# Two graph and expert layers on one core: who adds the normalised rows, when a scatter is waited for, and how one-hots are compared

## The chip, the cores and the metric

The kernel runs on one core of a Trainium2 chip. The metric is the device time of one execution in microseconds; of the kernel before there are three runs, with a median of 5243.22 us (5239.85 to 5244.68). One further execution was profiled. Engines are named as in the profile: PE is TensorE, ACT ScalarE, DVE VectorE, POOL GpSimd, SP SyncE.

## The reference

Two layers work on x (6250 nodes of 256 values) with 200000 edges sorted by destination. Each step normalises its input and adds its result:

```
x = x + gnn0(layernorm(x))   # ft = content @ W; e = leaky_relu(s_src[src] + s_dst[dst]); softmax over each
                             # node's edges; h = segment_sum(ft[src] * a); returns h + layernorm(x)
x = x + ffn0(layernorm(x))   # 8 experts, top 2 by softmax gates: gelu(x @ W1 + b1) @ W2 + b2
x = x + gnn1(layernorm(x))   # relu(x @ W + segment_sum((x @ M)[src], dst))
x = x + ffn1(layernorm(x))   # 8 experts, all of them, two hidden layers with batch norm and relu
```

So the first step adds the normalised row itself too: x becomes x + layernorm(x) + h.

## The kernel before

Nodes stand in 49 tiles of 128; `c.res` holds x in SBUF as [128, 49, 256] float32 for the whole run. Where a stage goes over groups, a group is 7 tiles, and there are 7. The stages run one after another with a barrier between them, and each engine has its own program in each stage; their order against each other is set by semaphores alone, written out by hand.

*prepare* (to 54 us) loads the edges and x, turns the edge lists (TensorE transposes, ScalarE copies) and works out per tile which units of 512 edges touch it. VectorE begins with `edge_f`, the conversion of the edges to float32 (L382). GpSimd clears tables and ends with an affine_select (L253).

*project* (55 to 175 us). Per group VectorE normalises (`normalise`, L455): seven bn_stats, seven bn_aggr, ScalarE's square root (`deviate`), a reciprocal, seven tensor_scalar that write xn (L472). TensorE transposes xn, ScalarE copies the transposes out, TensorE multiplies by W, VectorE copies the product to `rows`, SP stores it. GpSimd first clears `c.acc` (L536, [128, 49, 260] float32), then adds each group's xn to `c.res` (L540) and raises `blended`; in groups 1 to 4 it also gathers a piece of the run lists. `normal(g)` waits for the blending of group g-2, since xn has two buffers. ScalarE runs `deviate(g + 1)` after tile 3 of group g.

*attention* (175 to 2191 us) gathers the source rows of the edges by indirect DMAs of GpSimd (L809) and sums them by one-hot matmuls. Its `nodes` and `weight` tiles lie in PSUM.

*combine* (2191 to 2390 us) normalises again, chooses two experts per node and scatters each row twice into `slot_rows` by its slot (L1422, 14 indirect DMAs a group). Rows to scatter stand in three buffers, `slotted[g % 3]`. GpSimd waits for the indices (`to_ready`) and the copy of group g, issues 14 DMAs, waits until all have landed, and raises `slotted_free`. ScalarE's `second_norm(g)` (L1385) and VectorE's `choose(g)` wait for `slotted_free` at g-2. TensorE goes turn(g), count_before(g-1), route(g); turn(g) transposes what second_norm(g) wrote; count_before(g-1) yields the positions from which VectorE's place(g-1) makes the indices (L1498). VectorE then adds the attention sums of group g+1 to c.res (L1440). When all are placed, SP writes a zero pad behind each expert's rows (L1332).

*experts_gelu* and *collect* (2390 to 2942 us) run the chosen experts and fetch their results.

*sums_and_experts* (2942 us to the end). GpSimd gathers the source rows of a unit of 512 edges by four indirect DMAs (L2005) into one of 8 slots, SP counts them as landed, VectorE makes the unit's four 128x128 one-hots in bf16 by one comparison of `nodes` (float32, SBUF) with the destinations in `c.dst_all` (float32, SBUF) (L2293), TensorE multiplies (L2055, L2056) and frees the slot. A tile has some nine units; between the sums of two tiles TensorE runs a quarter of the experts' matmuls for four tiles that are summed. All engines loop over tiles in one order.

## Time and profile before

| | us |
|---|---|
| median of three runs | 5243.22 |
| the profiled execution | 5246.98 |
| its span, first to last instruction | 5245.3 |
| PE busy | 3922.4 (75%) |
| POOL busy | 3476.9 (66%) |
| DVE busy | 2228.3 (42%) |
| ACT busy | 1569.2 (30%) |
| granted TensorE clock, mean | 0.876 |

Busy time is what instructions took; issue and semaphore work is not in it. A row of a group names the line of the kernel, the engine, what is written from what, the count, and then busy us, the mean ns of one, and how long the engine sat idle ahead of them and until whom. In a timeline a row is one instruction, or several alike (x7), with its start and length in us.

### The profile page before, as it was taken

What the parts mean: (1) busy time and instruction counts of PE and PEld (TensorE: products, weight loads), DVE (VectorE), ACT (ScalarE), POOL (GpSimd) and SP (SyncE); (2) the same over time, 40 slices, a digit from 0 to 9 for tenths busy, and PEclk for the clock granted to TensorE, in tenths of its full rate; (3) what the DMA queues carried; (4) which work ended last, traced back from release to release, by engine and by line L of the source; (5) the groups of instructions that cost most, each with busy time, mean ns of one, the idle gap of its engine ahead of it and who ended that gap; (6) DMA issues with size and microseconds to landing.
All of it is one profiled execution on the core that took longest, in us unless ns stands there. A gap on an engine that the chain in (4) does not pass through costs nothing. (4 is left out here: it accounts for less than half of the span.)

```text
span 5245.3 us, 89406 instructions
## 1 busy us (share of the span) xinstructions
PE 3922.4 (75%) x17956; PEld 2580.5 (49%) x17957; DVE 2228.3 (42%) x5797; ACT 1569.2 (30%) x4250; POOL 3476.9 (66%) x3602
## 2 busy tenths in 40 slices
PE   5566666777777777646996459999988897786877
PEld 3444455555555555434664325555554454453535
DVE  5555555666666666651224323332322332231222
ACT  1233344444445454432333301221111121110102
POOL 3577777777777777362222477777777777777774
PEclk9778888888899999857998779999999998897978
DMA  3344444443444443132324755555555555555554
GB/s 107 97 107 107 107 107 107 107 107 107 107 107 107 107 106 100 48 114 96 96 88 152 234 159 159 160 162 162 160 160 161 156 163 162 155 159 162 157 158 110
DMA packets 382052, 680.26 MB, mean 130 GB/s; under 512 B 166642, under 2 KB 234337, under 8 KB 381867
## 3 DMA queue, kind: packets, MB, share of 16 engines
q0 software_dynamic: 201792, 597.03, 40.9%
q1 hardware_dynamic: 144562, 49.93, 4.1%
q10 hardware_dynamic: 35641, 32.63, 2.0%
q8 instruction: 25, 0.41, 0.0%
q14 instruction: 32, 0.26, 0.0%
HBM read 616.15 MB, written 62.36 MB: 129 GB/s over the span
## 5 line engine op out<-in xcount | busy, mean ns | idle before, releaser
L2005 POOL DMA_INDIRECT sums_and_experts_rows<-rows_sums,sums_and_experts_idx x1760 | 1715.7, 975 | 602.3 <-issue 563.5
L809 POOL DMA_INDIRECT attend_bounded_rows<-rows_attention,attend_bounded_idx x1568 | 1483.0, 946 | 517.7 <-issue 465.8
L2055 PE MATMUL sums_and_experts_accp<-sums_and_experts_rows,sums_and_experts_oh 128*128 x1752 | 679.3, 426 | 389.2 <-SPq L2022 334.9
L912 PE MATMUL attend_bounded_accp<-attend_bounded_msg,attend_bounded_oh 128*128 128x260 f32 x1952 | 642.7, 486 | 284.2 <-DVE attend_bounded_msg L1026 283.9
L912 PEld LDWEIGHTS attend_bounded_accp<-attend_bounded_msg,attend_bounded_oh 128*128 128x128 f32 x1952 | 450.9, 242 | 463.3 <-issue 205.3
L912 PE MATMUL attend_bounded_accp<-ttend_bounded_msg_second,attend_bounded_oh 128*128 128x260 f32 x1952 | 609.3, 439 | 71.1 <-DVE ttend_bounded_msg_second L1026 71.0
L2195 ACT ACTIVATE sums_and_experts_hid<-sums_and_experts_up,all_aff 128x512 f32<-128x512 f32 (+1 forms) x416 | 311.4, 752 | 1066.7 <-PE sums_and_experts_up L2096 564.6
L2056 PE MATMUL sums_and_experts_accp<-sums_and_experts_rows,sums_and_experts_oh 128*128 x1752 | 526.9, 301 | 0.0
L2055 PEld LDWEIGHTS sums_and_experts_accp<-sums_and_experts_rows,sums_and_experts_oh 128*128 x1752 | 184.0, 105 | 684.2 <-issue 553.1
L912 PEld LDWEIGHTS attend_bounded_accp<-ttend_bounded_msg_second,attend_bounded_oh 128*128 128x128 f32 x1952 | 365.4, 208 | 132.9 <-DVE ttend_bounded_msg_second L1026 95.2
L2293 DVE TENSOR_TENSOR sums_and_experts_oh<-sums_and_experts_nodes,all_dst_all 128x512 f32 x438 | 303.5, 693 | 211.7 <-PE sums_and_experts_accp L2056 146.1
L2304 DVE COPY sums_and_experts_both<-sums_and_experts_accp 128x256 f32<-128x256 f32 x49 | 20.8, 425 | 868.9 <-PE sums_and_experts_accp L2063 868.9
L2124 PE MATMUL sums_and_experts_yp<-sums_and_experts_wos,sums_and_experts_hid 128*128 128x256 f32 x1568 | 370.7, 391 | 15.9 <-ACT sums_and_experts_hid L2195 11.7
L858 ACT ACTIVATE attend_bounded_msg<-attend_bounded_rows,attend_bounded_msg 128x64 f32 x976 | 259.6, 337 | 365.5 <-DVE attend_bounded_weight L1024 362.0
L2096 PE MATMUL sums_and_experts_up<-sums_and_experts_xt,sums_and_experts_w1s 128*128 128x512 f32 (+1 forms) x832 | 359.5, 576 | 10.8 <-ACT sums_and_experts_xt L2204 10.8
L2107 PE MATMUL sums_and_experts_up<-sums_and_experts_hid,sums_and_experts_w2s 128*128 128x512 f32 (+1 forms) x832 | 356.1, 571 | 0.0
L2124 PEld LDWEIGHTS sums_and_experts_yp<-sums_and_experts_wos,sums_and_experts_hid 128*128 128x128 f32 x1568 | 303.4, 196 | 98.8 <-issue 48.9
L1003 DVE TENSOR_TENSOR attend_bounded_oh<-attend_bounded_nodes,attend_bounded_dl 128x512 f32<-128x512 f32 x488 | 313.1, 683 | 27.2 <-PE attend_bounded_accp L912 26.7
L1612 POOL DMA_INDIRECT results<-experts_gelu_y,experts_gelu_to x108 | 104.7, 969 | 324.3 <-DVE experts_gelu_y L1734 324.3
L2367 DVE SCALAR_TENSOR_TENSOR all_res<-sums_and_experts_yp,sums_and_experts_gates,all_res 128x256 f32 (+1 forms) x392 | 170.2, 479 | 326.1 <-PE sums_and_experts_yp L2124 324.2
L902 PE MATMUL attend_bounded_fe<-attend_bounded_fb,attend_bounded_oht 128*128 128x24 bf16 x1952 | 119.0, 177 | 230.7 <-ACT attend_bounded_oht L870 228.5
L994 DVE TENSOR_SCALAR attend_bounded_dl<-all_dst_all,all_base 128x8 f32 x245 | 63.1, 257 | 484.2 <-issue 484.2
(300 smaller groups left out, 5076.6 us busy)
## 6 DMA issues: line engine op xcount, KB each, us to landing
sums_and_experts_rows<-rows_sums,sums_and_experts_idx POOLq DMA_INDIRECT x1760, 3.1
attend_bounded_rows<-rows_attention,attend_bounded_idx POOLq DMA_INDIRECT x1568
experts_gelu_rows<-slot_rows SPq DMA_DIRECT2D x28, 516.0 KB, 3.8
collect_y<-results POOLq DMA_DIRECT2D x14, 896.0 KB, 7.0
rows_sums<-collect_thirds SPq DMA_DIRECT2D x7, 1344.0 KB, 5.2
sums_and_experts_own<-turned_rows ACTq DMA_DIRECT2D x53, 128.0 KB, 2.9
rows_attention<-project_rows SPq DMA_DIRECT2D x7, 910.0 KB, 4.5
turned_rows<-collect_xt SPq DMA_DIRECT2D x7, 896.0 KB, 4.2
```

Of the source, the lines that this page charges most:

```text
L809: pool.indirect_dma_start(rows[:, u, k, :], None, tab, bass.IndirectOffsetOnAxis(ap=idx[u][:, k:k + 1], axis=0)).then_inc(gathered[u], 16)
L858: last = act.activation(msg[p][h][:, KV:KV + 1, n, 0:HD], rows[:, ds(u, 1), h * HK + KV, n * HD:(n + 1) * HD], ACT.Copy, scale=msg[p][h][: ...
L912: return pe.matmul(accp[p][:, 0:H * A], oh[p][h][:, k, :], msg[p][h][:, k, :, :].rearrange("p h a -> p (h a)"), start=(h == 0 and k == 0), ...
L1003: dve.tensor_tensor(oh[p][h][:, :, :], spread(nodes[:, :].unsqueeze(1), [P, HK, P]), spread(dl[p][:, h * HK:(h + 1) * HK].unsqueeze(2), [P ...
L2005: pool.indirect_dma_start(rows[k][:, u, :], None, tab, bass.IndirectOffsetOnAxis(ap=idx[:, u, k:k + 1], axis=0)).then_inc(gathered[u][k % ...
L2055: pe.matmul(acc[:, :], mine, rows[k][:, ds(slot, 1), 0:2 * D].rearrange("p a d -> p (a d)"), start=False, stop=False)
L2056: last = pe.matmul(acc[:, 0:D], mine, rows[k][:, ds(slot, 1), 2 * D:].rearrange("p a d -> p (a d)"), start=False, stop=False)
L2096: last = pe.matmul(up[hc][:, 0:n], w1s[:, e, k, hc * P:(hc + 1) * P], xt[:, k, 0:n], start=(k == 0), stop=(k == KC - 1))
L2107: last = pe.matmul(up[2 + hc][:, 0:n], w2s[:, e, k, hc * P:(hc + 1) * P], hid[0][:, k, 0:n], start=(k == 0), stop=(k == KC - 1))
L2124: last = pe.matmul(yp[j // 2][:, (j % 2) * D:(j % 2 + 1) * D], hid[1][:, hc, j * P:(j + 1) * P], wos[:, e, hc, :], start=(hc == 0), stop=( ...
L2195: act.activation(hid[layer][:, hc, 0:n], up[2 * layer + hc][:, 0:n], ACT.Relu, scale=c.aff[:, layer, 0, e * HC + hc:e * HC + hc + 1], bias ...
L2293: dve.tensor_tensor(oh[:, ds(slot, 1), :, :].rearrange("p a k n -> p (a k) n"), spread(nodes[i % 2][:, :].unsqueeze(1), [P, UK, P]), sprea ...
```

## The change

In the preparation GpSimd clears `c.acc` at its end; the projection does so no longer. In the projection x + (x - mean) / sd is written as x * (1 + 1/sd) - mean / sd: VectorE makes the two factors per row (`grown`, `less_mean`), and ScalarE applies them in place, one activation per tile, behind the copy of that tile's transpose; GpSimd's addition is gone, and `blended` counts tiles. In combine the scatters count on two semaphores by parity, and GpSimd waits for group g-1 only after it has issued group g; `slotted_free` is raised then, and once more at the end. In the sums the one comparison of two tensors per unit becomes four comparisons of `nodes` with one column of `c.dst_all` as a pointer scalar.

```diff
--- before.py
+++ after.py
@@ -252,6 +252,7 @@
 
             pool.affine_select(out=c.sel[:, :, :], in_=c.sel[:, :, :], compare_op=ALU.not_equal, fill=1.0,
                                base=0, pattern=[[-1, H], [0, P]], channel_multiplier=1).then_inc(consts, 1)
+            pool.memset(c.acc[:, :, :], 0.0)
 
         @block.sync
         def _(sp):
@@ -453,7 +454,7 @@
                   (units_st, 16 * UNIT_PARTS)])
 
 
-def normalise(c, dve, ch, g, stats, mv, sd, rstd, xn, var_ready, sd_ready, nth):
+def normalise(c, dve, ch, g, stats, mv, sd, rstd, xn, grown, less_mean, var_ready, sd_ready, nth):
 
 
     z = c.z
@@ -468,6 +469,8 @@
     dve.wait_ge(sd_ready, after(nth))
     ch.link(dve.reciprocal(rstd[:, :], sd[:, :]))
     dve.wait_ge(var_ready, after(nth))
+    dve.tensor_scalar(grown[:, :], rstd[:, :], 1.0, None, ALU.add)
+    dve.scalar_tensor_tensor(less_mean[:, :], mv[:, :, 0], -1.0, rstd[:, :], ALU.mult, ALU.mult)
     for j in range(z.G):
         last = dve.tensor_scalar(xn[:, j, 0:z.D], c.res[:, ds(g * z.G + j, 1), :].rearrange("p a d -> p (a d)"),
                                  mv[:, j, 0:1], rstd[:, j:j + 1], ALU.subtract, ALU.mult)
@@ -509,6 +512,8 @@
         entry = c.sb(ctx, "entry", [P, 1])
         inside = c.sb(ctx, "inside", [P, z.T])
         shift = c.sb(ctx, "shift", [P, 1])
+        grown = [c.sb(ctx, f"grown{m}", [P, G]) for m in range(2)]
+        less_mean = [c.sb(ctx, f"less_mean{m}", [P, G]) for m in range(2)]
         blended = s("blended")
         list_step, list_ready, list_held = (c.sem(c.ctx, n) for n in ("list_step", "list_ready", "list_held"))
         list_moved = c.pool_dma_sem(c.ctx, "list_moved")
@@ -533,11 +538,7 @@
                     pool.wait_ge(list_moved, i * 32 + 32)
                     alone(c, pool)
 
-            pool.memset(c.acc[:, :, :], 0.0)
             for g in range(z.NG):
-                pool.wait_ge(xn_ready, after(g + 1))
-                group = c.res[:, g * G:(g + 1) * G, :]
-                pool.tensor_tensor(group, group, xn[g % 2][:, :, 0:z.D], ALU.add).then_inc(blended, 1)
                 if 1 <= g <= 4:
                     lists(g - 1)
 
@@ -548,8 +549,8 @@
             def normal(g):
                 ch.begin(g)
                 dve.wait_ge(turned, after(max(g - 1, 0) * G))
-                dve.wait_ge(blended, after(max(g - 1, 0)))
-                normalise(c, dve, ch, g, stats[g % 2], mv[g % 2], sd[g % 2], rstd[g % 2], xn[g % 2], var_ready, sd_ready, g + 1).then_inc(xn_ready, 1)
+                dve.wait_ge(blended, after(max(g - 1, 0) * G))
+                normalise(c, dve, ch, g, stats[g % 2], mv[g % 2], sd[g % 2], rstd[g % 2], xn[g % 2], grown[g % 2], less_mean[g % 2], var_ready, sd_ready, g + 1).then_inc(xn_ready, 1)
                 ch.end()
 
             before, behind, less = (c.listed[:, n, :] for n in range(3))
@@ -597,6 +598,10 @@
 
                         act.wait_ge(ft_ready, after(g * G))
                     act.activation(xt[:, j, :, :], tp[j % 2][:, :, :], ACT.Copy).then_inc(xt_ready, 1)
+                    if j == 0:
+                        act.wait_ge(xn_ready, after(g + 1))
+                    row = c.res[:, g * G + j, :]
+                    act.activation(row, row, ACT.Identity, scale=grown[g % 2][:, j:j + 1], bias=less_mean[g % 2][:, j:j + 1]).then_inc(blended, 1)
                     if j == G // 2 and g + 1 < z.NG:
                         deviate(g + 1)
 
@@ -629,8 +634,8 @@
                              rows[g % 2][:, :, z.D:]).then_inc(stored[g % 2], 16)
             for n in range(2):
                 sp.wait_ge(stored[n], after((z.NG + 1 - n) // 2 * 32))
-        c.retire([(dve_step, 2 * z.NG)] + [(sem, z.NG) for sem in (var_ready, sd_ready, xn_ready, blended)]
-                 + [(sem, z.T) for sem in (turned, xt_ready, ft_ready, rows_ready)] + [(stored[n], (z.NG + 1 - n) // 2 * 32) for n in range(2)])
+        c.retire([(dve_step, 2 * z.NG)] + [(sem, z.NG) for sem in (var_ready, sd_ready, xn_ready)]
+                 + [(sem, z.T) for sem in (turned, xt_ready, ft_ready, rows_ready, blended)] + [(stored[n], (z.NG + 1 - n) // 2 * 32) for n in range(2)])
 
 
 
@@ -1313,7 +1318,7 @@
         (w_in, dve_step, var_ready, sd_ready, scale_ready, xm_ready, added, turned, xt_ready,
          lg_ready, lg_used, e_ready, either_ready, pos_ready, pos_used, to_ready, copied, slotted_free,
          pad_zero, pad_ready, counted, padded) = (c.sem(c.ctx if n in lasting else ctx, n) for n in names)
-        scattered = c.pool_dma_sem(ctx, "scattered")
+        scattered = [c.pool_dma_sem(ctx, f"scattered{n}") for n in range(2)]
         block = c.block(ctx)
         NW = 2
 
@@ -1420,9 +1425,12 @@
                 for j in range(G):
                     for m in range(2):
                         pool.indirect_dma_start(slot_rows, bass.IndirectOffsetOnAxis(ap=to[g % 3][:, j, m:m + 1], axis=0),
-                                                slotted[g % 3][m][:, j, :], None).then_inc(scattered, 16)
-                pool.wait_ge(scattered, (g + 1) * (G * 2 * 16))
-                pool.sem_inc(slotted_free, 1)
+                                                slotted[g % 3][m][:, j, :], None).then_inc(scattered[g % 2], 16)
+                if g > 0:
+                    pool.wait_ge(scattered[(g - 1) % 2], ((g - 1) // 2 + 1) * (G * 2 * 16))
+                    pool.sem_inc(slotted_free, 1)
+            pool.wait_ge(scattered[(NG - 1) % 2], ((NG - 1) // 2 + 1) * (G * 2 * 16))
+            pool.sem_inc(slotted_free, 1)
 
         @block.vector
         def _(dve):
@@ -2290,9 +2298,10 @@
                     slot = q & (SL - 1)
                     dve.wait_ge(rows_free, past(rows_free, q + 1))
                     alone(c, dve)
-                    dve.tensor_tensor(oh[:, ds(slot, 1), :, :].rearrange("p a k n -> p (a k) n"),
-                                      spread(nodes[i % 2][:, :].unsqueeze(1), [P, UK, P]),
-                                      spread(c.dst_all[:, ds(e * UK, UK)].unsqueeze(2), [P, UK, P]), ALU.is_equal).then_inc(onehot_ready, 1)
+                    for k in range(UK):
+                        last = dve.tensor_scalar(oh[:, ds(slot, 1), k, :].rearrange("p a n -> p (a n)"), nodes[i % 2][:, :],
+                                                 c.dst_all[:, ds(e * UK + k, 1)], None, ALU.is_equal)
+                    last.then_inc(onehot_ready, 1)
                     dve.reg_add(r, r, 1)
 
             def finish(n, i, b):
```

## Rows read from the trace of the kernel before

**Rows 1.** The windows by stage: length, busy us and instructions per engine, granted clock, DMA.

```profile
55.00:175.00 120.00, 76.10 (x294) 55.61 (x294) 75.75 (x232) 18.18 (x56) 45.53 (x20) 0.87 0.24 74
...
2191.00:2390.00 199.00, 73.88 (x539) 67.62 (x539) 101.97 (x317) 67.77 (x110) 107.80 (x99) 0.50 0.29 87
...
2942.00:5246.00 2304.00, 1875.92 (x7422) 1082.56 (x7422) 624.14 (x1314) 368.94 (x506) 1715.66 (x1760) 0.90 0.58 159
```

**Rows 2.** The page's costliest groups: busy us, mean ns, idle before and its releaser.

```profile
L2005 POOL DMA_INDIRECT sums_and_experts_rows<-rows_sums,sums_and_experts_idx x1760 | 1715.7, 975 | 602.3 <-issue 563.5 <-PE sums_and_experts_accp L2056 36.3 <-DMA sums_and_experts_idx<-src_runs 2.4
...
L2293 DVE TENSOR_TENSOR sums_and_experts_oh<-sums_and_experts_nodes,all_dst_all 128x512 f32 x438 | 303.5, 693 | 211.7 <-PE sums_and_experts_accp L2056 146.1 <-DVE sums_and_experts_nodes L2282 34.7 <-issue 5.4
```

**Rows 3.** The gathers of the last stage by line: ns min/median/max; idle us, times.

```profile
L2005 POOL DMA_INDIRECT sums_and_experts_rows<-rows_sums,sums_and_experts_idx x1760: 942/946/1462, 2946.9 to 5211.3; - x196
...
  PE sums_and_experts_accp L2056: 36.3, 74
```

**Rows 4.** The timeline in the last stage: start us, us, engine, line.

```profile
3499.55 0.69 DVE L2293 TENSOR_TENSOR sums_and_experts_oh<-sums_and_experts_nodes,all_dst_all 128x512 f32 x1
...
3499.80 1.27 POOL L2005 DMA_INDIRECT sums_and_experts_rows<-rows_sums,sums_and_experts_idx  x1 [0.30 <-issue]
```

**Rows 5.** The timeline in the attention stage.

```profile
2142.31 0.95 DVE L1026 TENSOR_TENSOR attend_bounded_msg<-attend_bounded_rows,attend_bounded_weight 128x768 f32<-128x768 f32 x1
...
2142.81 0.95 POOL L809 DMA_INDIRECT attend_bounded_rows<-rows_attention,attend_bounded_idx  x1 [0.30 <-issue]
```

**Rows 6.** Operations with a pointer scalar: timeline, one line's view, a group.

```profile
3237.92 1.39 DVE L2332 TENSOR_SCALAR sums_and_experts_xn<-all_res,sums_and_experts_mv,sums_and_experts_rstd 128x256 f32<-128x256 f32 x4 [0.29 <-DVE sums_and_experts_rstd L2326]
...
3238.38 1.09 POOL L2005 DMA_INDIRECT sums_and_experts_rows<-rows_sums,sums_and_experts_idx  x1 [0.30 <-issue]
...
L2282 DVE TENSOR_SCALAR sums_and_experts_nodes<-all_iota,all_base x49: 285/286/495, 2944.1 to 4928.1; 128x128 f32<-128x128 f32 x49
...
L1728 DVE TENSOR_SCALAR experts_gelu_offset<-experts_gelu_b2s,experts_gelu_gate 128x256 f32 x108 | 30.8, 349 | 4.4 <-issue 4.4
```

**Rows 7.** The timeline where the preparation, the projection and combine begin.

```profile
8.35 0.64 POOL L253 TENSOR_SCALAR_AFFINE_SELECT all_sel<-all_sel 128x512 f32<-128x512 f32 x1
...
13.42 2.36 DVE L382 CAST prepare_edge_f<-prepare_edge_i 128x2048 f32<-128x2048 int32 x2 [13.30 <-DMA prepare_edge_i<-in_dst]
...
54.60 10.72 POOL L536 MEMSET all_acc<- 128x12740 f32 x1 [45.61 <-POOLq L134]
...
59.22 8.18 DVE L472 TENSOR_SCALAR project_xn<-all_res,project_mv,project_rstd 128x256 f32<-128x256 f32 x7
...
2191.52 0.96 POOL L1415 MEMSET combine_attention_pad<- 128x1032 f32 x1 [34.48 <-POOLq L134]
...
2191.56 0.94 DVE L1502 COPY bine_attention_filled_to<-all_home 128x8 f32<-128x8 f32 x1 [4.75 <-PEq L134]
```

**Rows 8.** The projection: the timeline, and the group of its normalising.

```profile
118.28 0.30 ACT L590 ACTIVATE project_sd<-project_mv,all_eps 128x7 f32<-128x7 f32 x1 [1.70 <-DVE project_mv L466]
...
118.84 2.35 DVE L472 TENSOR_SCALAR project_xn<-all_res,project_mv,project_rstd 128x256 f32<-128x256 f32 x7
...
L472 DVE TENSOR_SCALAR project_xn<-all_res,project_mv,project_rstd 128x256 f32<-128x256 f32 x49 | 28.2, 644 | 0.3
```

**Rows 9.** Combine: the group of its scatters, and the timeline.

```profile
L1422 POOL DMA_INDIRECT slot_rows<-ombine_attention_slotted,combine_attention_to x98 | 106.8, 1090 | 80.1 <-issue 30.7 <-DVE combine_attention_to L1498 30.5 <-DMA slot_rows<-ombine_attention_slotted,combine_attention_to 18.9
...
2222.96 2.72 POOL L1422 DMA_INDIRECT slot_rows<-ombine_attention_slotted,combine_attention_to  x1 [30.48 <-DVE combine_attention_to L1498]
...
2314.20 3.55 ACT L1385 ACTIVATE ombine_attention_slotted<-all_res,combine_attention_shift,combine_attention_rstd 128x256 f32<-128x256 f32 x7 [6.69 <-POOLq L1425]
...
2321.78 0.18 DVE L1498 CAST combine_attention_to<-combine_attention_to_f 128x14 int32<-128x14 f32 x1
...
2336.19 14.66 SPq L1332 DMA_DIRECT2D slot_rows<-combine_attention_pad  x8
...
2361.87 0.97 POOL L1422 DMA_INDIRECT slot_rows<-ombine_attention_slotted,combine_attention_to  x1 [8.25 <-DMA slot_rows<-ombine_attention_slotted,combine_attention_to]
```

## Prediction

> **What bounds the kernel now.** I read the page first, then the windows by stage, then the groups of the gathers, then the timeline at single instructions. The profiled execution took 5246.98 us (span 5245.3); the median of the runs shown is 5243.22. The sums work against the former, and I move the result by the same -3.8 us.
>
> The last stage, sums and experts, takes 2304 of the span's 5245 us, and VectorE is busy in 624 of them [rows 1]. What bounds it is GpSimd issuing gathers: 1760 of them, 0.975 us mean, each behind about 0.30 us of issue [rows 2, 4]. It waited for TensorE only 36.3 us, 14.1 of them once near the end [rows 3]. 1760 x (0.946 + 0.305) = 2202, plus that wait, plus what lengthens single gathers: 1715.7 - 1760 x 0.946 = 50.7 us [rows 2, 3].
>
> Where these 50.7 come from: the one-hot comparison (L2293) starts at 3499.55 and lasts 0.69; the gather that starts while it runs, at 3499.80, takes 1.27 us instead of 0.95. 3499.55 + 0.69 - 0.13 = 3500.11, less 3499.80 is 0.31: the gather waits until about 0.13 us before the comparison's end, then does its 0.95 [rows 4]. In the attention stage VectorE's tensor by tensor work costs the gathers nothing: a 0.95 us multiply from 2142.31 runs while the gather of 2142.81 starts, and that takes 0.95 [rows 5]. The code says what differs: there one input (weight, and nodes for its one-hots) lies in PSUM; at L2293 both inputs lie in SBUF. So a vector operation that uses both of its SBUF reads holds GpSimd at the start of a gather. Of the 50.7 us I put 48 on the 438 comparisons, the rest on the 49 of L2310.
>
> In combine GpSimd is the bound too: 98 scatters, 106.8 us busy, 80.1 idle, of which 30.5 ahead of the first and 91 x 0.30 issue; 22 us are left for six waits between groups [rows 9].
>
> **Part 1, one-hots by scalar.** 438 operations of 0.693 us go, 1752 come. A 128x128 compare-like operation with a pointer scalar takes 0.286; four 256-wide ones in a row cost 30.8 / 108 = 0.285 each where one takes 0.348 [rows 6], so a 128-wide one costs 0.285 - (0.348 - 0.286) = 0.22 and a unit about 0.95 us: VectorE gets 0.25 x 438 = 110 us more work. It is idle 1680 us of this stage [rows 1], one-hots are made up to eight units ahead, and by the code TensorE has three expert steps before it when VectorE turns to a new block, so I cost this at nothing; without that cover it would be up to 110.
>
> Does the new form still hold GpSimd? From 128 to 256 columns the time grows by 0.062 us [rows 6], 0.48 ns a column, twice as quick as the 0.693 of 512 columns allows for, so it reads its one input through both ports. And it holds: the gather at 3238.38, begun under the second of four such operations, took 1.09 [rows 6]. But it got away after that one, though two more followed at once. So the hold is per instruction: about 0.1 us for a 128-wide one, against 0.53 for the old. Had the starts no common rhythm, the old form would cost (0.53 x 0.27) / 1.25 = 0.11 us a unit (48 / 438 is that), the new 4 x (0.1 x 0.05) / 1.25 = 0.02. The ends: no hold at all, -48; every old collision turned into one of 0.1 us (half of the 438 units), -48 + 24 = -24. I take 12 left: -36. TensorE has little slack in places, and I give back 2 for it: -34. With the TensorE slack worse than that, the lower end of the gain is 15.
>
> The Trainium skill, page "SBUF — State Buffer", section "SBUF: two separate sides", has the stricter rule: whichever of VectorE's two-port operation and GpSimd's comes first keeps the shared pair for the whole instruction, the other fully blocks, and descriptors can't be written meanwhile. [...]
>
> **Part 2, combine waits a group late.** What goes: the landing waits. But the slot count is now raised for group g-1 only when group g has been issued. ScalarE's second normalisation of group h needs count h-2, which now comes after the scatters of group h-2 instead of after the landing of h-3. And TensorE counts the slots of group h-1 only behind the transposes of group h, which read that normalisation. So the indices of group h-1 need the issue of group h-2 to be finished, and GpSimd has nothing else to do. The length of that loop is in the trace: ScalarE starts at 2314.20, the indices are written at 2321.78 + 0.18 [rows 9], 7.8 us, and with both handovers the gap is 8.2 us. It stands ahead of groups 2, 3, 4 and 5 (h from 3 to 6); before, ScalarE waited on this count too (6.69 us at 2314.20), but beside running scatters [rows 9].
> The sum: four gaps of 8.2 instead of some 2.8, +21.5; the other two, 2.5 and 8.25 [rows 9], become 0.3, -10.1. The first scatter behind a fresh index write always meets VectorE's next two-input addition of 2.03 us: at the first group it took 2.72 instead of 0.97 [rows 9]. A group is 14 x 0.97 + 13 x 0.30 = 17.5 us and its holds (4.2 in group 0 as before, then 1.6, 3.2, 3.2, 1.9 and none): 14 in all instead of 106.8 - 98 x 0.97 = 11.7, +2.5. So the groups end at 2244.7, 2264, 2293, 2322, 2350, 2375.5 and 2393.3, the last 13.9 late. The last index write hangs from ScalarE's start for group 6, which moves from 2314.2 to 2349.9, and with it the pad writes: they started at 2336.2 and held a landing until 2361.6 [rows 9], 25.4 us, so now from 2372 until 2397, against 2381.7 for everything landed before (2379.4 and a landing). Together +15.5. Bounds: +9 (holds rarer, pads free) and +20.
>
> **Part 3, memset moved.** 10.72 us in the projection, from 54.60; VectorE's first normalising operation is caught under it, the seven take 8.18 instead of 2.35 [rows 7, 8]: -5.8. In the preparation GpSimd ends at 8.99, so the memset covers 9.0 to 19.7. At 13.42 VectorE converts the edges [rows 7], 2048 columns in 1.18 us each, so both ports. A copy of 8 columns, issued at 2191.56 under a 0.96 us memset, took 0.94 [rows 7]: a GpSimd memset holds such copies to its end. So edge_f comes 6.3 us late, and the transposes, copies and run lists of the preparation all hang from it: +6.3. Net +0.5; the ends are -5.8 (not caught) and +6.3.
>
> **Part 4, node rows grown on ScalarE.** What goes: GpSimd's seven additions, which catch VectorE's normalising of later groups as the memset does that of the first: 28.2 us for 49 operations, where seven free ones take 2.35, so 11.7 too many, 5.8 by the memset and 5.9 by these [rows 7, 8]. What comes: 49 activations; seven such in combine take 3.55 us, 0.51 each [rows 9]. ScalarE idles most of this stage, but its order matters: the deviation of the next group stands behind four tiles. ScalarE now waits there 1.70 us for VectorE [rows 8]; four activations are 2.0, so +0.35 a group, and two small vector operations, below the 0.286 of rows 6, +0.25 together: six periods, +3.8. In the last group the transposes follow ScalarE tile by tile, each 0.51 later less the little that they hid: +3. TensorE's longest pauses go with the held operations; its granted clock was 0.87 in this stage over 76 us of work [rows 1], so at most 10 us lie there, and I take a quarter, -2.5. Sum 3.8 + 3 - 5.9 - 2.5 = -1.6 (-8 to +7).
>
> **Sum.** -34 + 15.5 + 0.5 - 1.6 = -19.6: profiled execution 5227.5, median 5223.7.
>
> **The rivals.**
> A (slower): the four comparisons, issued 0.2 us apart, keep GpSimd out until the last is done. For: a queue of ready operations is just what the one GpSimd waits for comes against. Against: rows 6. Price: a hold of 0.77 instead of 0.53 us, 48 x (0.77 / 0.53)^2 = 101, +53 instead of -34: +67, 5310. It decides as soon as more than a third of the collisions last through all four.
> B: combine's loop is short or covered, and the waits go as the words of the change say: -22 for all six, less 7 that the pads keep, -15 instead of +15.5: 5193. For: the landing waits are real. Against: the order of the queues just read, with the handover of 7.8 us in the trace.
> C: GpSimd's saved time isn't TensorE's to use. TensorE is busy 1876 of 2304 us [rows 1] and GpSimd waited for it 74 times; if the catching up after each expert part is too slow, or late one-hots hold it, only 12 us come through: +2.5, 5246.
> D: each of the four comparisons stretches a gather by its whole length wherever it falls, 438 x (0.95 - 0.11) = +368 instead of -34: 5626. Against: the gather of 3238.38 [rows 6]. [...]
>
> **How the numbers follow.** Forecast 0.66, A 0.10, B 0.09, C 0.14, D 0.01. What a measurement can tell from no change is 0.2%, 10.5 us. The forecast's own range is 5205 to 5242 (-38 to -1), of which 0.06 is within 0.2%. Faster: 0.60 + 0.09 + 0.02 of C = 0.71; same 0.06 + 0.10 of C = 0.16; slower A, D and 0.02 of C = 0.13. The range reaches down into B and up over C: 5198 to 5250.
>
> **What would show it.** The gathers' mean falls from 0.975 to about 0.953 and their count of long ones (up to 1.46) goes; the last stage shortens by 34. GpSimd's scatters show four gaps of about 8 us and combine ends 15 late. The edge conversion's first instruction takes 7.5 us; the first normalising seven 2.4. Wrong it would be with gathers above 1.0 us in the mean (A), scatters without gaps (B), or TensorE waits at the gathers' side growing by tens of us (C).

## The result and the profile after

The changed kernel takes 5173.76 us (median of four runs, 5171.44 to 5176.77), the kernel before 5242.49 in the same series (5239.85 to 5244.68): a ratio of 0.9869, 95% interval 0.9852 to 0.9887. That is 69 us saved. I had predicted 5224, with a range down to 5198, so the direction was right and the size was not: most of the miss lies in combine, where I had forecast a loss.

The profiled execution's span went from 5245.3 to 5171.6 us. Cut at marks that both traces have, the 73.7 us lie here:

| stretch | before | after | difference | forecast |
|---|---|---|---|---|
| start to the projection's first statistics | 55.50 | 61.50 | +6.0 | +6.3 |
| to its first product with W | 16.05 | 11.14 | -4.9 | -5.8 |
| first to last product | 95.97 | 87.44 | -8.5 | -1.6 |
| to attention's first gather | 14.07 | 14.07 | 0 | 0 |
| from there to combine's start | 2009.93 | 2010.23 | +0.3 | 0 |
| combine's start to its last scatter | 187.88 | 166.60 | -21.3 | +13.9 (+15.5 with the pads) |
| to the sums' first gather | 567.54 | 567.04 | -0.5 | 0 |
| the sums' first to last gather | 2265.35 | 2220.68 | -44.7 | -34 |
| rest | 33.0 | 32.9 | -0.1 | 0 |

The windows of the changed kernel over the projection, combine and the sums (length, busy us and instructions of PE, PEld, DVE, ACT and POOL, granted clock, DMA share, GB/s); they answer to [rows 1]:

```profile
61.10:174.10 113.00, 74.36 (x294) 53.14 (x294) 67.12 (x254) 41.30 (x106) 7.19 (x12) 0.88 0.30 81
...
2184.40:2351.00 166.60, 73.89 (x539) 67.61 (x539) 102.03 (x317) 67.78 (x110) 106.56 (x99) 0.50 0.32 103
...
2918.00:5172.00 2254.00, 1854.38 (x7333) 1079.72 (x7420) 715.29 (x2620) 369.29 (x506) 1669.36 (x1760) 0.91 0.59 163
```

TensorE does the same work as before (some of its 7422 records are missing from the second trace). GpSimd's busy time in the sums is 46 us smaller and VectorE's 91 us larger, and the stage is shorter by what GpSimd lost.

The costliest groups of the changed kernel (busy us, mean ns of one, idle before and its releasers), in answer to [rows 2, 3] and to the scatters of [rows 9]:

```profile
L2013 POOL DMA_INDIRECT sums_and_experts_rows<-rows_sums,sums_and_experts_idx x1760 | 1669.4, 948 | 604.0 <-issue 557.0 <-PE sums_and_experts_accp L2064 44.0 <-DMA sums_and_experts_idx<-src_runs 3.0
...
L1427 POOL DMA_INDIRECT slot_rows<-ombine_attention_slotted,combine_attention_to x98 | 105.6, 1078 | 60.0 <-DVE combine_attention_to L1506 30.5 <-issue 29.5
...
L2302 DVE TENSOR_SCALAR sums_and_experts_oh<-sums_and_experts_nodes,all_dst_all 128x128 f32 x1752 | 397.8, 308 | 224.4 <-issue 123.3 <-PE sums_and_experts_accp L2064 69.0 <-DVE sums_and_experts_nodes L2290 31.9
```

The gathers' mean fell from 0.975 to 0.948 us, which is as good as undisturbed (0.946). Their idle time rose by only 1.7 us. The scatters of combine wait for nothing any more but the first indices (30.5) and 29.5 us of issue: there is no gap of 8 us, the wait for landed data of 18.9 us is gone, and nothing took its place.

The preparation, the projection and combine in the changed kernel's timeline (start us, us, engine, line), in answer to [rows 7, 9]:

```profile
8.93 10.71 POOL L255 MEMSET all_acc<- 128x12740 f32 x1
...
14.35 7.50 DVE L383 CAST prepare_edge_f<-prepare_edge_i 128x2048 f32<-128x2048 int32 x2 [14.23 <-DMA prepare_edge_i<-in_dst]
...
65.37 2.35 DVE L475 TENSOR_SCALAR project_xn<-all_res,project_mv,project_rstd 128x256 f32<-128x256 f32 x7
...
2236.53 0.97 POOL L1427 DMA_INDIRECT slot_rows<-ombine_attention_slotted,combine_attention_to  x1 [0.31 <-issue]
2237.51 0.25 ACT L1402 ACTIVATE combine_attention_lg<-combine_attention_lg 128x56 f32<-128x56 f32 x1
2237.80 2.34 POOL L1427 DMA_INDIRECT slot_rows<-ombine_attention_slotted,combine_attention_to  x1 [0.30 <-issue]
2240.45 1.08 POOL L1427 DMA_INDIRECT slot_rows<-ombine_attention_slotted,combine_attention_to  x1 [0.30 <-issue]
2241.60 3.55 ACT L1390 ACTIVATE ombine_attention_slotted<-all_res,combine_attention_shift,combine_attention_rstd 128x256 f32<-128x256 f32 x7 [3.85 <-POOLq L1431]
2241.84 0.99 POOL L1427 DMA_INDIRECT slot_rows<-ombine_attention_slotted,combine_attention_to  x1 [0.30 <-issue]
```

In the first rows the edge conversion, two instructions, takes 7.50 us instead of 2.36, and its first ends 1.1 us behind the memset's end. It also starts 0.93 us later than in the kernel before (14.35 against 13.42), because the edges landed later; over the ten traces they landed between 13.07 and 14.46 us, with and without the memset, so this part is not the change's.

The last five rows hold the answer to combine. Group 1's fourteen scatters start at 2237.80. By the code GpSimd counts group 0's rows as free (L1431) only behind those fourteen. Yet ScalarE is released by that very line at 2241.60, when two of the fourteen have been done. "POOLq" in the row is GpSimd's own program, as against the engine POOL: the program had put all fourteen into the engine's queue and had gone on, and the count is raised by the program.

### The profile page after: what moved, and what is told of

The parts are those of the page before. It is cut to its first block and busy times, and to the rows that moved or that the text cites. A ratio compares the mean times of both kernels' runs of the same rounds, so it can differ in the third digit from the quotient of the medians.

```text
span 5171.6 us, 91523 instructions
## 1 busy us (share of the span) xinstructions
PE 3887.3 (75%) x17867; PEld 2565.9 (50%) x17957; DVE 2315.1 (45%) x7125; ACT 1591.5 (31%) x4299; POOL 3401.3 (66%) x3595
## 5 line engine op out<-in xcount | busy, mean ns | idle before, releaser
L2013 POOL DMA_INDIRECT sums_and_experts_rows<-rows_sums,sums_and_experts_idx x1760 | 1669.4, 948 | 604.0 <-issue 557.0
L2063 PE MATMUL sums_and_experts_accp<-sums_and_experts_rows,sums_and_experts_oh 128*128 x1709 | 651.8, 420 | 294.1 <-SPq L2030 238.6
L2064 PE MATMUL sums_and_experts_accp<-sums_and_experts_rows,sums_and_experts_oh 128*128 x1752 | 521.4, 298 | 69.3 <-SPq L2030 65.7
L2302 DVE TENSOR_SCALAR sums_and_experts_oh<-sums_and_experts_nodes,all_dst_all 128x128 f32 x1752 | 397.8, 308 | 224.4 <-issue 123.3
```

Of the source, the lines that this page charges most:

```text
L2013: pool.indirect_dma_start(rows[k][:, u, :], None, tab, bass.IndirectOffsetOnAxis(ap=idx[:, u, k:k + 1], axis=0)).then_inc(gathered[u][k % ...
L2063: pe.matmul(acc[:, :], mine, rows[k][:, ds(slot, 1), 0:2 * D].rearrange("p a d -> p (a d)"), start=False, stop=False)
L2064: last = pe.matmul(acc[:, 0:D], mine, rows[k][:, ds(slot, 1), 2 * D:].rearrange("p a d -> p (a d)"), start=False, stop=False)
L2302: last = dve.tensor_scalar(oh[:, ds(slot, 1), k, :].rearrange("p a n -> p (a n)"), nodes[i % 2][:, :], c.dst_all[:, ds(e * UK + k, 1)], No ...
```

## Experiments

**The parts one by one.** Each part of the change alone on the kernel before, to see whether the parts add up and where each stands. The one-hots:

```diff
-                    dve.tensor_tensor(oh[:, ds(slot, 1), :, :]..., spread(nodes...), spread(c.dst_all...), ALU.is_equal)
+                    for k in range(UK):
+                        last = dve.tensor_scalar(oh[:, ds(slot, 1), k, :]..., nodes[i % 2][:, :],
+                                                 c.dst_all[:, ds(e * UK + k, 1)], None, ALU.is_equal)
```

> The kernel before with the scalar one-hots alone. Of the whole change's trace: gathers of the last stage 1715.7 -> 1669.4 us busy, first gather to last 2265.4 -> 2220.7. Theory S (the hold goes): 5242.5 - 45 = 5197.5, gathers' busy time near 1670, the four comparisons lengthening gathers by under 5 us in all. My prediction's term: -34, 5208. Rival U (the last stage is shorter only because TensorE or the clock profits from the other parts): under -25, above 5217.

Measured: 5197.94 us against 5244.7, ratio 0.991 (0.9895 to 0.9925), so 47 us. First gather to last 2222.6 us, gathers 1668.7 us busy, and the comparisons lengthened them by 3.2 us in all. Theory S holds, U falls.

Combine's late wait alone (the two semaphores and the last raise, as in the change, are left out here):

```diff
-                pool.wait_ge(scattered, (g + 1) * (G * 2 * 16))
-                pool.sem_inc(slotted_free, 1)
+                if g > 0:
+                    pool.wait_ge(scattered[(g - 1) % 2], ((g - 1) // 2 + 1) * (G * 2 * 16))
+                    pool.sem_inc(slotted_free, 1)
```

> The kernel before with combine's late wait alone. Theory Q (GpSimd's own program runs up to 12 scatters ahead of the engine, so it raises the count when two scatters of the next group are done): no gap between groups over 0.4 us, 166.6 us from the stage's start to the last scatter instead of 187.9, so 5242.5 - 21 = 5221. My prediction's term: +15.5, 5258, with four gaps of 8 us.

Measured: 5226.23 us (5212.66 to 5236.78), ratio 0.9959 (0.9945 to 0.9973): 21 us by the ratio. Combine takes 169.7 us to its last scatter instead of 187.9 and has no gap over 0.31 us between groups; the 3 us more than in the whole change are longer scatters (108.7 us busy). The profiled execution was the slowest of the five, 5236.78 us: its sums took 9 us more than those of the kernel before, so what the part is worth is read from combine's stage. Theory Q holds; my term is off by its sign.

The projection's and the preparation's part alone (the rest of the diff):

> The kernel before with the projection's and the preparation's part alone. From the two traces: preparation +6.0, from the first statistics to the first product -4.9, the six periods and the last group -8.5, so -7.4: 5235. My prediction's terms: +0.5 - 1.6 = -1.1, 5241.4. Theory K (TensorE's granted clock fell in the two groups in which VectorE's normalising was held 6.0 and 4.4 us, and their products then took 14.9 and 13.1 us instead of 9.1): all products of groups 2 to 4 take about 9.1 us. Rival: the jumps come from the lists' transfers, and remain.

Measured: 5239.88 us, ratio 0.9994 (0.9985 to 1.0003). By the runs that is between 8 us less and 2 us more, which can't tell the 7.4 us less of the two traces from the 1.1 of my prediction; the trace has the same stretches as the whole change to about 1 us (statistics from 61.38, first gather of attention at 173.01). The three ratios multiply to 0.9863, the whole change has 0.9869, so the parts add up.

What gained in the projection is seen in a kernel that still has the old one. The timeline of the kernel with the one-hots alone, from the normalising of group 3 on, and under it the window of its slow products, then two stretches by the granted clock (groups are counted from 0):

```profile
97.68 2.35 DVE L472 TENSOR_SCALAR project_xn<-all_res,project_mv,project_rstd 128x256 f32<-128x256 f32 x7
98.02 3.62 PE L616 MATMUL project_ft<-all_wall,project_xt 128*128 128x264 f32 x8
...
100.78 3.95 POOL L540 TENSOR_TENSOR all_res<-all_res,project_xn 128x1792 f32<-128x1792 f32 x1 [4.66 <-DMA src_runs<-project_list_rows]
101.01 3.74 DVE L570 TENSOR_TENSOR project_shift<-project_shift,project_entry 128x1 f32<-128x1 f32 x1
...
105.43 0.77 DVE L584 COPY project_rows<-project_ft 128x264 f32<-128x264 f32 x2 [0.34 <-DVE project_entry L572]
106.01 7.46 PE L616 MATMUL project_ft<-all_wall,project_xt 128*128 128x264 f32 x20 [4.38 <-DVE project_rows L584]
108.15 0.43 DVE L584 COPY project_rows<-project_ft 128x264 f32<-128x264 f32 x1 [1.94 <-PE project_ft L616]
109.91 0.43 DVE L584 COPY project_rows<-project_ft 128x264 f32<-128x264 f32 x1 [1.33 <-PE project_ft L616]
```

```profile
106.00:113.50 7.50, 7.49 (x22) 5.95 (x23) 1.94 (x5) 0.00 (x0) 2.16 (x3) 0.62 0.23 72
...
104.80:111.60 6.80, 5.59 (x13) 4.38 (x14) 1.85 (x6) 0.00 (x0) 1.79 (x3) 0.50 0.18 52
111.70:118.40 6.70, 4.42 (x25) 3.18 (x25) 5.17 (x21) 2.46 (x8) 3.97 (x1) 1.00 0.55 167
```

GpSimd's addition waited for a list's transfer, so it fell on VectorE's later work: a one-column addition takes 3.74 us under it. The product copies stand behind that, both product buffers are full, and TensorE stands still for 4.38 us. In this pause its granted clock falls to the lower level, 1.2 GHz: it is 0.50 from 104.8 to 111.6 us and 1.00 behind that, 0.62 over the slow products. The copies of the next products come 1.76 us apart (108.15, 109.91), where at the upper level they come 0.89 apart. In the kernel before it is the normalising that is caught, once for 6.00 and once for 4.35 us instead of 2.35, and its two groups take 19.4 and 17.6 us. The same place in the changed kernel, by the windows:

```profile
101.00:114.60 13.60, 10.53 (x43) 7.50 (x43) 9.63 (x39) 5.64 (x16) 1.77 (x3) 0.88 0.40 115
114.60:128.30 13.70, 10.62 (x45) 7.61 (x43) 9.75 (x40) 5.75 (x16) 1.75 (x3) 0.87 0.36 109
```

Each of these groups now takes 13.7 us at a clock of 0.87, so the lower level still has a part of it, and a smaller one. The products of a long group take 13 to 15.5 us. Such groups stand in all three traces with GpSimd's addition (the kernel before, one-hots alone, combine alone), and in none of the seven without it, where the products of groups 2 to 4 take 9.1. The lists' transfers are in all ten, so the rival falls. Theory K holds in its main point: the pause and the longer stretch at the lower clock go with the addition. Its cause in detail (how much is the pause, how much the clock) isn't separated.

**Who raises the count.** The changed kernel, with one edit: the count is raised by an instruction of the engine, which queues behind the scatters (`mark` is a tile of its own, and the last raise, left out here, is edited alike).

```diff
                 if g > 0:
                     pool.wait_ge(scattered[(g - 1) % 2], ((g - 1) // 2 + 1) * (G * 2 * 16))
-                    pool.sem_inc(slotted_free, 1)
+                    pool.memset(mark[:, g - 1:g], 0.0).then_inc(slotted_free, 1)
```

> The changed kernel, but the count of free rows is raised by a one-column memset of GpSimd, which stands in the engine's queue behind the fourteen scatters, and no longer by GpSimd's own program. Theory Q: this is what my prediction had assumed. ScalarE's normalisation of group h then starts only when the scatters of group h-2 have run, so four gaps of about 8.2 us appear ahead of groups 2 to 5, combine ends 31 to 36 us later, 5173.8 + 33 = 5207. Rival R (the loop of 7.8 us that I read is covered by something else): gaps stay at 0.3 us, and the time within 3 us of 5174.

Measured: 5212.33 us, ratio 0.9941 (0.9925 to 0.9956), 38.6 us above the changed kernel. Its timeline between groups 1 and 2, and the group of its scatters:

```profile
2257.16 0.97 POOL L1428 DMA_INDIRECT slot_rows<-ombine_attention_slotted,combine_attention_to  x1 [0.30 <-issue]
2258.12 0.12 POOL L1432 MEMSET combine_attention_mark<- 128x1 f32 x1
2258.28 3.55 ACT L1391 ACTIVATE ombine_attention_slotted<-all_res,combine_attention_shift,combine_attention_rstd 128x256 f32<-128x256 f32 x7 [19.23 <-POOL combine_attention_mark L1432]
...
2265.87 0.17 DVE L1507 CAST combine_attention_to<-combine_attention_to_f 128x14 int32<-128x14 f32 x1
...
2266.32 2.69 POOL L1428 DMA_INDIRECT slot_rows<-ombine_attention_slotted,combine_attention_to  x1 [8.07 <-DVE combine_attention_to L1507]
```

```profile
L1428 POOL DMA_INDIRECT slot_rows<-ombine_attention_slotted,combine_attention_to x98 | 109.3, 1116 | 91.0 <-DVE combine_attention_to L1507 62.8 <-issue 28.2
```

ScalarE now waits 19.23 us for the mark, and the scatters of group 2 start 8.07 us behind those of group 1. Beside the 30.5 ahead of the first scatter there are 32.3 us of waits, four of 8.07. They stand ahead of groups 2 to 5. This is the picture that I had drawn for the change, nearly to the number: from first to last scatter 170.4 us instead of the 156.4 of before, +13.9. So the loop of my prediction is there; only the point from which it starts was wrong. Theory Q holds, R falls.

**Length or kind.** What of the one-hots' gain is the short instruction, and what the pointer scalar? Four tensor by tensor comparisons of 128 columns, and one comparison of 512 columns with a pointer scalar. The second kernel compares all four with the unit's first destination column, so its sums are not the reference's; it is there for its time alone.

```diff
-    last = dve.tensor_scalar(oh[:, ds(slot, 1), k, :]..., nodes[i % 2][:, :], c.dst_all[:, ds(e * UK + k, 1)], None, ALU.is_equal)
+    last = dve.tensor_tensor(oh[:, ds(slot, 1), k, :]..., nodes[i % 2][:, :], spread(c.dst_all[:, ds(e * UK + k, 1)], [P, P]), ALU.is_equal)
```

> The changed kernel, but each of the four comparisons of a unit is a tensor by tensor operation of 128 columns (nodes against the broadcast destination column) and not one with a pointer scalar. Theory L (length): what holds a gather lasts until some 0.13 us before the end of one vector instruction, of either kind; four short ones of some 0.2 us hold as little as the scalar ones, gathers' busy time under 1680 us, 5173.8 within 4. Theory K (kind): two inputs from SBUF hold, a pointer scalar doesn't; 48 us of holds come back in part, gathers above 1695 us busy, 5195 to 5220. Rival A of my prediction in its two-input form: the gather stays out through all four, above 5220.

```diff
-    for k in range(UK):
-        last = dve.tensor_scalar(oh[:, ds(slot, 1), k, :]..., nodes[i % 2][:, :], c.dst_all[:, ds(e * UK + k, 1)], None, ALU.is_equal)
+    last = dve.tensor_scalar(oh[:, ds(slot, 1), :, :]..., spread(nodes[i % 2][:, :].unsqueeze(1), [P, UK, P]),
+                             c.dst_all[:, ds(e * UK, 1)], None, ALU.is_equal)
```

> The changed kernel, but with one pointer-scalar comparison of 512 columns per unit: all four one-hots are made from the unit's first destination column, so the sums are not those of the reference; all engines do the same number of everything else. Theory L: an instruction of some 0.41 us holds for up to 0.24 us, some 10 us in all, gathers near 1678 us busy, 5174 + 7 = 5181. Theory K: a pointer scalar doesn't hold however long: gathers at 1669, 5174 or, with 87 us less work for VectorE, a little below.

Measured: 5188.52 us (ratio 0.9894, 0.9879 to 0.9909) and 5193.02 us (0.9907, 0.9892 to 0.9922), 15 and 19 us above the changed kernel. Both theories missed a part: the gathers' 1685.7 us below lie above L's 1680 and under K's 1695, and with one wide scalar comparison they lost more than either had. The gathers and the comparisons, of the kernel with four tensor comparisons:

```profile
L2013 POOL DMA_INDIRECT sums_and_experts_rows<-rows_sums,sums_and_experts_idx x1760 | 1685.7, 958 | 605.2 <-issue 564.7 <-PE sums_and_experts_accp L2064 35.4 <-DMA sums_and_experts_idx<-src_runs 5.2
...
L2302 DVE TENSOR_TENSOR sums_and_experts_oh<-sums_and_experts_nodes,all_dst_all 128x128 f32 x1752 | 394.9, 287 | 254.7 <-issue 147.1 <-PE sums_and_experts_accp L2064 73.7 <-DVE sums_and_experts_nodes L2290 34.0
```

and of the kernel with one wide scalar comparison:

```profile
L2013 POOL DMA_INDIRECT sums_and_experts_rows<-rows_sums,sums_and_experts_idx x1760 | 1690.3, 960 | 605.6 <-issue 555.7 <-PE sums_and_experts_accp L2064 47.2 <-DMA sums_and_experts_idx<-src_runs 2.7
...
L2301 DVE TENSOR_SCALAR sums_and_experts_oh<-sums_and_experts_nodes,all_dst_all 128x512 f32 x438 | 217.4, 496 | 272.0 <-PE sums_and_experts_accp L2064 161.7 <-issue 78.8 <-DVE sums_and_experts_nodes L2290 31.2
```

What gathers lost (their time over 0.946 us) while a comparison was running when they started, added up over each trace:

| a unit's comparisons | length of one (median) | gathers lost |
|---|---|---|
| one tensor by tensor, 512 columns (before) | 0.693 us | 48.4 us |
| one with a pointer scalar, 512 columns | 0.486 us | 23.5 us |
| four tensor by tensor, 128 columns | 0.286 us | 19.2 us |
| four with a pointer scalar, 128 columns (the change) | 0.283 us | 3.3 us |

A wide scalar comparison holds too, so theory K in its pure form falls. A gather that begins 0.15 us into the 0.486 is lengthened by 0.21 (56 gathers), one that begins 0.50 into the 0.693 by 0.05 (18 gathers). Over all gathers of more than 0.97 us that begin under a comparison, the gather comes free 0.13 us before the instruction's end in the median, 0.10 us with the wide scalar. With a hold of h = length - 0.13, and starts without a common rhythm, a unit costs h x h / 2 / 1.25 by my estimate, so 438 units cost 56 us in the first row (h = 0.563) and 22 in the second (h = 0.356; with 0.10 it would be 26), near what was measured. So length sets it in these two.

The last two rows have the same length and differ sixfold, and here the free start fails: it would give 16 to 17 us for each. Among the tensor form's gathers 251 of 379 start in the same four slots of 25 ns (0.10, 0.30, 0.50 and 0.70 us into a unit's comparisons), and lose 0.06 each; of the scalar form's 305 it is 17. The gathers keep step with the one form and not with the other.

The traces show one more difference between the forms, in VectorE's own times. Of the scalar comparisons of the changed kernel that begin 0.5 to 0.8 us into a running gather, 400 of 462 take over 0.30 us themselves (0.37 in the mean, up to 0.53); of the tensor by tensor ones of 128 columns none of 361 does, and of those of 512 columns none of 137 takes over 0.71. So the hold also goes the other way, for the scalar form alone, and this is why its mean in the page's row is 308 ns and its median 283. Whether this is what keeps the gathers out of step with it, no run separates.

By the order of edits, two thirds of the gain (1715.7 to 1685.7 us of gathers) come from four short instructions and a third (to 1669.4) from the pointer scalar. In the other order the pointer scalar, which is also shorter at 512 columns, gives 25.4 us and the splitting 20.9, so these are no fixed shares.

**Further holds.** The same remedy for combine's two long operations (the scaling of the attention sums, left out here, is split alike):

```diff
-                dve.tensor_tensor(mine, mine, att, ALU.add).then_inc(added, 1)
+                for j in range(G):
+                    last = dve.tensor_tensor(mine[:, j, :, :], mine[:, j, :, :], att[:, j, :, :], ALU.add)
+                last.then_inc(added, 1)
```

> The changed kernel, with combine's two vector operations of 2.03 us (attention sums scaled, and added to the rows: 128x1792, both inputs in SBUF) split into seven each. Theory L: a scatter is held at most by the rest of one short instruction, so the 10.6 us that scatters lose to holds in combine fall to under 2, and the stage is 8 us shorter: 5166. Rival: between instructions that stand 0.05 us apart GpSimd finds no way in and is held through all seven: 5174, no change.

Measured: 5168.75 us, ratio 0.986 (0.9844 to 0.9875), 5.0 us under the changed kernel. The intervals of the two ratios overlap, so the gain rests on the stage's length in the traces. The group of its scatters:

```profile
L1427 POOL DMA_INDIRECT slot_rows<-ombine_attention_slotted,combine_attention_to x98 | 98.6, 1006 | 61.3 <-DVE combine_attention_to L1511 31.7 <-issue 29.6
```

The scatters are 7.0 us less busy (105.6 to 98.6; without any hold they would take 95.1), and the first indices come 1.2 us later, since the seven parts of the addition ahead of them take 2.44 us together instead of 2.03. To its last scatter the stage is 5.7 us shorter. Theory L has the mechanism and 2 to 3 us too much of it; the rival, that GpSimd is held through all seven, falls.

And, on top of the split additions, the clearing of the sums where VectorE has idle time to give:

```diff
-            dve.tensor_copy(nth[:, :, :, :], nth_i[:, :, :, :])
+            ch.link(dve.tensor_copy(nth[:, :, :, :], nth_i[:, :, :, :]))
 ...
+            pool.wait_ge(dve_step, after(5))
             pool.memset(c.acc[:, :, :], 0.0)
```

> As the kernel with combine's additions split, and the clearing of the sums waits in the preparation until VectorE has made its last conversion ahead of the long reductions (21 us instead of 9 us). Theory H (the 6.05 us that the preparation lost are the edge conversion held under the memset, 7.50 instead of 1.4 us): the conversion takes 1.4 again, the small conversions at 26 us are caught instead, but VectorE has 8.4 us of idle time behind them, so the preparation gets its 6 us back: 5166 - 6 = 5160. Rival: the memset itself is held by the reductions and comes late, or what hangs from the small conversions is late: at most 2 us back.

Measured: 5162.39 us, ratio 0.9846 (0.9832 to 0.9859), 6.4 us under the kernel with the split additions, 11.4 under the changed kernel and 81 us (0.0154 of 5243.76) under the kernel before. Its preparation in the timeline:

```profile
14.58 2.36 DVE L384 CAST prepare_edge_f<-prepare_edge_i 128x2048 f32<-128x2048 int32 x2 [14.46 <-DMA prepare_edge_i<-in_dst]
...
22.98 10.72 POOL L256 MEMSET all_acc<- 128x12740 f32 x1 [14.00 <-DVE prepare_unit_nth L398]
...
27.59 6.19 DVE L405 CAST all_ident_b<-all_ident 128x128 bf16<-128x128 f32 x1
...
36.36 0.18 DVE L410 TENSOR_TENSOR all_wall<-prepare_wa,prepare_posw 128x16 f32<-128x16 f32 x1 [2.38 <-PE prepare_wa L354]
```

The edge conversion takes 2.36 us again. The memset catches the small conversions instead (6.19 us), but VectorE still waits 2.38 us for TensorE behind them, so nothing is late by it. The two reductions from 22.96 run beside the memset unharmed. The projection's statistics start at 56.59 instead of 61.50, 4.9 us earlier; the edges landed at 14.46 here, which is why it is not 6. Theory H holds, with the conversion's undisturbed time at 2.36 us and not the 1.4 that I had written.

## Why the prediction was wrong, step by step

**The bound and part 1.** The reading held: the sums are bound by GpSimd's gathers, and what lengthens them are VectorE's comparisons. The term that was mis-sized is the residual hold: I left 12 us and gave back 2 for TensorE's slack, and they were 3.3 and 1.7. The last stage shortened by 44.7, close to my lower end of -48. The cover for VectorE's extra work held: the sums got shorter by as much as the gathers. Rival D, a comparison that stretches a gather wherever it falls, isn't seen: gathers in which a comparison begins, with none running at their start, take 0.946 us in the mean before (117 of them) and 0.945 after (156). Only with the wide scalar comparison are some lengthened, 13 of 124 to between 0.97 and 1.06 us. Where the gather came first it is the comparison that was lengthened, and only that with a pointer scalar, as shown above. My sum had no term for this; VectorE's idle time hid it. Rival A (held through all four) isn't seen either, in the tensor form no more than in the scalar one.

**Part 2 is the step that failed.** It reads: "the slot count is now raised for group g-1 only when group g has been issued". I took "issued" for "executed by the engine", and began the 7.8 us loop at the end of the fourteen scatters. GpSimd's program doesn't wait for the engine: it puts the scatters into a queue. In the changed kernel it raises the count when two of the fourteen are done, so with twelve outstanding. The loop then starts some 17 us earlier, beside running scatters, as before the change, and costs nothing. The kernel with the count in the engine's queue shows what I had calculated (four gaps of 8.07 against my 8.2, the last scatter 13.9 late against my 13.9). Everything behind the failed sentence was right and it was all void.

This could be read before. In the trace of the kernel before, GpSimd's program passes a unit's wait for a free slot with exactly twelve gathers not yet ended in 317 of 440 units of the sums, and with never more; the changed kernel has 296 of 440. The timelines list no semaphore instructions, but [rows 9] name the releaser of ScalarE's wait as POOLq, the program, and not as POOL. The Trainium skill, page "Perfetto Trace Analysis", section "DMA Instruction — SWDGE (GPSIMD)", says that such an instruction is pushed into a wait queue and the sequencer is then ready for the next; the trace agrees, and adds the depth that it showed here, twelve. With it rival B would have been the forecast.

Of B I had withheld 7 us for the pads. They cost nothing: from the last scatter to the sums' first gather it is 567.0 us, against 567.5 in the kernel before.

**Part 3** was right to about 1 us in both halves, the first in part by luck: the edge conversion ends 6.1 us later (I had 6.3), of which 5.1 are the hold and 0.9 the later landing of the edges, the first normalising seven take 2.35 us, and the stretch ahead of the first product is 4.9 shorter. That there was a place for the memset that costs nothing, I did not see: VectorE's 8.4 us of waiting for TensorE (to 35.19 us) stood in the timeline of the kernel before. I had written that the conversion's first instruction would take 7.5 us; it took 6.37, and the two together 7.50.

**Part 4** has two mis-sized terms. I charged +6.8 us for ScalarE's work on the groups' periods and the last group; the undisturbed groups show +1.1 (12.50, 15.76, 13.54 and 10.73 us before, 12.61, 15.68, 13.67 and 11.67 after). The likely reason is that ScalarE's four activations fall into the time that it had waited for VectorE ahead of the deviation, 1.70 us before and 0.1 us in the same group after. And of the 10 us of clock I took a quarter; the two groups with a pause (19.4 and 17.6 us) lost 5.7 and 4.0 us over 13.7, holds and clock together 9.6 where I had 8.4.

**In the sum** I was 54 us off in the profiled span: 37 by combine, 11 by the residual hold, 6 by preparation and projection. The chances failed in the same place: 0.09 for rival B was the chance that a sentence on a queue, which I hadn't tested against any row, was wrong. The range ended at 5198, with B's 5193 outside it and no case in which one-hots and combine both go well. The kernel that raises the count as I had assumed takes 5212.33 us, inside my range; what took the result out of it is the failed step.

## What to carry to other kernels

Where one engine waits for a count that GpSimd raises behind DMAs, ask who raises it: a semaphore instruction of its program comes up to a dozen DMAs before the engine gets there, an instruction of the engine comes behind them. If a VectorE instruction with two SBUF inputs or a pointer scalar runs while GpSimd issues DMAs, its length is the first thing that costs: split it, and look for the long one first. Of two forms of one length try both: here they differed sixfold. A long GpSimd memset or addition belongs beside VectorE's waits and reductions, because here the conversion that it caught took the whole rest of it, and TensorE's pause behind such a hold went with a lower clock.

## What the runs showed of the hardware

- GpSimd's program ran at most twelve indirect DMAs ahead of the engine: twelve outstanding in 317 of 440 units before and in 296 of 440 after, and at 2241.60 in combine.
- A gather that starts under a VectorE comparison of either form comes free some 0.13 us before that instruction's end (medians of 0.127, 0.127 and 0.128 us at lengths of 0.693, 0.286 and 0.283; 0.100 at 0.486). Two forms of the same length (0.286 and 0.283) lost 19.2 and 3.3 us.
- The other way, pointer-scalar comparisons that begin 0.5 to 0.8 us into a gather are lengthened (400 of 462 above 0.30 us, where 0.283 is the median), tensor by tensor ones are not (0 of 361).
- VectorE's reductions of 2.2 us each (2048 columns) run beside a GpSimd memset without loss, a conversion of 128 columns was held to its end (6.19 us).
- A one-column VectorE addition took 3.74 us under a GpSimd addition of 3.95 us; TensorE's pause of 4.38 us behind it was followed by a granted clock of 0.50 to 111.6 us, and by products 1.76 us apart instead of 0.89.
